# Kept steps of a four-layer graph network: twelve gathered tiles and four fetched tiles in a chunk of sixteen

## The chip, the cores and the metric

The kernel runs on one core of a Trainium2 chip, in one launch. The metric is the time of that launch in device microseconds (us), the median of several runs. The core has five engines that run side by side and meet only in semaphores: TensorE (PE in the profile, with its weight loads as PEld), VectorE (DVE), ScalarE (ACT), GpSimd (POOL) and SyncE (SP, which here only issues DMAs). A profile is one execution of the same program, recorded by the chip.

## The reference

Four graph layers on 12,500 nodes with 16 features and 412,500 edges, each behind a layer norm and with a residual. The last layer makes a 16 x 16 matrix for each edge once, and uses it in four steps:

```python
w = _kernel_net(edge_attr, kW1, kb1, kW2, kb2, kW3, kb3).reshape(-1, LATENT, LATENT)
...
for i in range(DEPTH):                       # DEPTH = 4
    msg = jnp.einsum('ei,eio->eo', nodes[src], w)
    agg = jax.ops.segment_sum(msg, dst, num_segments=n)
    agg = agg * inv_deg
    nodes = jax.nn.gelu(agg + nodes @ root_W[i] + root_b[i])
```

The first step computes `w` and stores it in HBM; the other three, called the kept steps, load it back. What a kept step does for each edge is: take the row of 16 features of its source node (`nodes[src]`), multiply the edge's matrix by it, and sum the products of edges with the same destination.

## The kernel before

The edges are padded to 128 x 3232. A tile is 128 edges, one to a partition; a **chunk** is C = 16 tiles; there are 202 chunks, two to a turn of the loop. `edge_pass` runs one pass over all chunks, with a `kind`: "weighted" (first layer), "relational" (third), "kernel_net" (first step of the last layer) and "kernel_kept" (three times, depth 1 to 3). All engines have their own loop over the chunks, and each waits on semaphores for what it needs; nothing else sets the order.

A source row reaches the chunk in one of two ways. **Gathered**: GpSimd issues one indirect DMA a tile (`gather_chunk`, L601), which writes 128 rows of 16 numbers from the table in HBM to `got`. There are J0 = C - X such gathers a chunk. **Fetched**: for the last X tiles of a chunk, TensorE multiplies the table, split into three bfloat16 parts (`tparts`, 13 pieces of 128 places), by a matrix of ones and zeros (`place_hot`) that marks each edge's place; the result `in_place` is masked by VectorE (`picked`, L1018), multiplied by `fold` on TensorE (`in_row`, L787) and copied to `got` by VectorE (`fetch`, L1026). `place_hot` comes from ScalarE for nine of the 13 pieces (L949 `near`, then one L954) and from VectorE for four (L1011), two chunks ahead. X is 4 in the weighted and relational passes, 0 in kernel_net and 5 in the kept passes. XH is the number of PSUM banks over which the X x 128 columns are spread (two halves of 320 columns for X = 5, one of 512 for X = 4).

In a kept pass SP loads the chunk's matrices to `w_in` in four pieces of 512 KB, the broadcasts `place_b` and `range_b` of X x 128 numbers, and the gathers' indices, and stores the results. VectorE's order in a chunk is: four L1011 for the chunk after next; wait for all J0 gathers of this chunk; then product and reduction for four groups of four tiles, interleaved (product 0, product 1, reduction 0, product 2, and so on; L1077 and L1085), the copy of the fetched rows ahead of the first group that needs them; then a carry (L1110), the scan (L1118) that sums runs of the same destination, and `picked` for the next chunk. ScalarE turns the scan's result out (L939). GpSimd may be up to four chunks ahead of VectorE, for `got` has four buffers (RING).

The lines that decide where the copy stands:

```python
J0 = C - X
...
product(0)
for g in range(1, GROUPS):                   # GROUPS = 4, G = 4 tiles each
    if X and g == GROUPS - -(-X // G):
        fetch(k, b, r, c)
    product(g)
    reduce(g - 1)
...
reduce(GROUPS - 1)
```

Of the kernel before, what the change touches and what calls it, by code (L numbers as in the profile page):

```python
# [26 lines left out]
ACT = mybir.ActivationFunctionType  # L27
AX = mybir.AxisListType.X

# [77 lines left out]
def build(nc, a, out):  # L107
    with ExitStack() as ctx:
# [85 lines left out]
        layernorm(nc, SB)  # L194
        store_table(nc, h, table16)
        edge_pass(nc, a, SB, "weighted", table16)
        node_slots(nc, SB)
        collect(nc, SB, sums16, D)
# [13 lines left out]
        relation_rows(nc, SB)  # L212
        store_table(nc, rows, table32)
        edge_pass(nc, a, SB, "relational", table32)
        collect(nc, SB, sums32, 2 * D)
        sum_unsorted(nc, a, SB, sums32, 2 * D)
# [3 lines left out]
        for depth in range(DEPTH):  # L220
            root_rows(nc, SB, depth)
            store_table(nc, h, table16)
            edge_pass(nc, a, SB, "kernel_kept" if depth else "kernel_net", table16)
            collect(nc, SB, sums16, D)
            sum_unsorted(nc, a, SB, sums16, D)
            node_update_3(nc, SB, depth)
# [379 lines left out]
def edge_pass(nc, a, SB, kind, table):  # L606

    W = 32 if kind == "relational" else 16
    F = 32 if kind == "relational" else 16
    X = {"weighted": 4, "relational": 4, "kernel_net": 0, "kernel_kept": 5}[kind]  # L610
    FW = D + 1 if kind == "relational" else D
    fold = SB["fold_rel"] if kind == "relational" else SB["fold"]
    XH = -(-X // 4)
    XC = X * P // max(XH, 1)
    J0 = C - X
    XE = X * P
    copies = kind != "kernel_net"
# [4 lines left out]
    with ExitStack() as ctx:  # L622
        def sb(name, shape, dt=F32):
            return ctx.enter_context(nc.sbuf_tensor(unique(nc, name), shape, dt))
# [9 lines left out]
        outb = sb("outb", [P, HALVES, C, F])  # L634
        if X:
            tparts = sb("tparts", [P, PIECES, KT, P], BF16)
# [1542 lines left out]
```

## Time and profile before

| what | value |
|---|---|
| time, median of 3 runs | 25,828.9 us (25,825.0 to 25,868.2) |
| the profiled execution's own time | 25,832.3 us |
| its span, first to last instruction | 25,830.6 us |
| busy: TensorE / weight loads | 20,702 us (80%) / 13,218 us (51%) |
| busy: VectorE | 19,607 us (76%) |
| busy: GpSimd | 18,851 us (73%) |
| busy: ScalarE | 13,740 us (53%) |
| gathers L601, all passes | 14,746, busy 14,868 us, 1008 ns each |
| TensorE's granted clock, mean | 0.895 of full speed |
| first gather of the first kept pass, last gather of the third | 16,175 us, 25,626 us |

The busy shares are means over stages with different limits. The last layer's three kept passes are the last 37% of the span. In the views a line such as L601 is the line of the kernel; "idle before" is the engine's idle time ahead of those instructions with what ended it, and "issue" there is time in which the engine waited for nothing that the profile shows. TensorE's ends are modelled.

### The profile page before, as it was taken

What the parts mean: (1) busy time and instruction counts of PE and PEld (TensorE: products, weight loads), DVE (VectorE), ACT (ScalarE), POOL (GpSimd) and SP (SyncE); (2) the same over time, 40 slices, a digit from 0 to 9 for tenths busy, and PEclk for the clock granted to TensorE, in tenths of its full rate; (3) what the DMA queues carried; (4) which work ended last, traced back from release to release, by engine and by line L of the source; (5) the groups of instructions that cost most, each with busy time, mean ns of one, the idle gap of its engine ahead of it and who ended that gap; (6) DMA issues with size and microseconds to landing.
All of it is one profiled execution on the core that took longest, in us unless ns stands there. A gap on an engine that the chain in (4) does not pass through costs nothing. (4 is left out here: it accounts for less than half of the span.)

```text
span 25830.6 us, 410211 instructions
## 1 busy us (share of the span) xinstructions
PE 20702.1 (80%) x121460; PEld 13217.6 (51%) x122068; DVE 19607.1 (76%) x31791; ACT 13740.0 (53%) x14669; POOL 18851.4 (73%) x17471
## 2 busy tenths in 40 slices
PE   5777739999996888886888886888868888688886
PEld 2333326666664555553444443565645666456664
DVE  5555538888886999985777775888868888688886
ACT  4666611111112666661222221888868888588885
POOL 5777757777774766666777776777767777677776
PEclk9888869999998999997888887999989999899998
DMA  2222224555552222222333332666646666466664
GB/s 46 41 42 42 41 53 91 94 92 92 92 92 59 73 74 74 73 70 83 118 118 119 118 118 88 176 180 177 179 124 178 179 178 178 123 178 178 178 177 122
DMA packets 2180417, 2912.61 MB, mean 113 GB/s; under 512 B 949828, under 2 KB 1664914, under 8 KB 2152598
## 3 DMA queue, kind: packets, MB, share of 16 engines
q1 hardware_dynamic: 1249746, 2296.36, 29.8%
q0 software_dynamic: 785120, 164.87, 8.7%
q10 hardware_dynamic: 145440, 450.17, 4.6%
q8 instruction: 37, 0.61, 0.0%
q14 instruction: 74, 0.61, 0.0%
HBM read 2238.08 MB, written 671.60 MB: 113 GB/s over the span
## 5 line engine op out<-in xcount | busy, mean ns | idle before, releaser
L601 POOL DMA_INDIRECT got<-table,idx x14746 | 14867.9, 1008 | 5499.1 <-issue 4437.5
L778 PE MATMUL in_place<-place_hot,tparts 128*128 128x320 bf16 (+1 forms) x62800 | 11074.7, 336 | 2561.5 <-ACT place_hot L954 2528.6
L778 PEld LDWEIGHTS in_place<-place_hot,tparts 128*128 128x128 bf16 x63408 | 6400.8, 103 | 6635.8 <-ACT place_hot L954 2854.7
L949 ACT ACTIVATE near<-place_b,far_lanes 128x640 bf16<-128x640 f16 (+1 forms) x9180 | 6302.8, 771 | 214.5 <-DMA place_b<-place_row 214.0
L1085 DVE TENSOR_REDUCE msg<-prod 128x64 f32<-128x1024 f32 x4040 | 4905.6, 1214 | 103.2
L954 ACT ACTIVATE place_hot<-near,one 128x5760 bf16<-128x5760 bf16 (+1 forms) x1020 | 4805.9, 4712 | 33.2
L1458 POOL DMA_INDIRECT added<-rows,add_idx x2020 | 3320.4, 1644 | 956.4 <-issue 867.8
L1077 DVE TENSOR_TENSOR prod<-w_in,got 128x1024 f32<-128x1024 f32 x2424 | 2912.9, 1221 | 672.9 <-DMA got<-table,idx 558.5
L1501 PE MATMUL acc<-hot,spread 128*128 128x392 bf16 x14544 | 2848.5, 353 | 0.0
L939 ACT ACTIVATE outb<-run 128x256 f32<-128x256 f32 (+1 forms) x1010 | 741.5, 734 | 3522.6 <-DVEq L1122 3522.6
L1501 PEld LDWEIGHTS acc<-hot,spread 128*128 128x128 bf16 x14544 | 1497.8, 106 | 1022.2 <-issue 259.4
L890 ACT ACTIVATE h<-h1p,b 128x512 f32<-128x512 f32 x808 | 544.3, 686 | 2681.3 <-DVE wcopy L1070 2543.3
L830 PE MATMUL wmat<-k,h 128*128 128x256 f32 x6464 | 1689.8, 412 | 0.0
L830 PEld LDWEIGHTS wmat<-k,h 128*128 128x128 f32 x6464 | 1349.0, 209 | 568.9 <-issue 366.5
L1070 DVE TENSOR_TENSOR wcopy<-wmat,b 128x1024 f32<-128x1024 f32 x808 | 988.6, 1223 | 819.6 <-PE wmat L830 722.5
L865 PE MATMUL h2p<-h,k 128*128 128x512 f32 x1616 | 1103.3, 770 | 587.9 <-ACT h L890 587.9
L1011 DVE TENSOR_SCALAR place_hot<-place_b,lanes 128x640 bf16<-128x640 f16 (+1 forms) x4080 | 1398.1, 404 | 13.3 <-DMA place_b<-place_row 13.3
L830 PE MATMUL wmat<-wrel,onehot 90*128 90x256 bf16 x9696 | 1195.4, 273 | 48.9 <-DVE prod L1077 44.8
L1018 DVE SCALAR_TENSOR_TENSOR picked<-range_b,range_col,in_place 128x640 f32<-128x640 f16 (+1 forms) x1015 | 839.6, 827 | 409.3 <-DVE run L1118 302.4
L1571 ACT ACTIVATE act_msg<-msg 128x256 f32<-128x256 f32 x202 | 77.4, 383 | 1984.6 <-PE msg L1491 1984.6
L830 PEld LDWEIGHTS wmat<-wrel,onehot 90*128 90x128 bf16 x9696 | 931.9, 98 | 386.6 <-DVE prod L1077 140.8
L1491 PEld LDWEIGHTS msg<-w_msg,tmp 128*128 128x128 f32 x6464 | 885.8, 206 | 469.2 <-DVE tmp L1617 419.6
(253 smaller groups left out, 18485.5 us busy)
## 6 DMA issues: line engine op xcount, KB each, us to landing
w_in<-kept SPq DMA_DIRECT2D x2424, 512.0 KB, 3.3
kept<-wcopy ACTq DMA_DIRECT2D x808, 512.0 KB, 2.7
got<-table,idx POOLq DMA_INDIRECT x14746
attr<-in_edge_attr SPq DMA_DIRECT2D x202, 1024.0 KB
sums<-outb SPq DMA_DIRECT2D x1010, 128.0 KB
rows<-in_src_row SPq DMA_DIRECT2D x202, 640.0 KB
place_b<-place_row SPq DMA_DIRECT2D x612, 160.0 KB
range_b<-range_row SPq DMA_DIRECT2D x609, 160.0 KB
```

Source lines behind the costliest of these rows:

```text
L601: pool.indirect_dma_start(out=dst[:, j * width:(j + 1) * width], out_offset=None, in_=table, in_offset=bass.IndirectOffsetOnAxis(ap=idx[:, ...
L778: mm = pe.matmul(in_place[b][:, h, :], tparts[:, s, t, :], place_hot[:, b, t, h * XC:(h + 1) * XC], start=(t == 0 and s == 0), stop=(t == ...
L830: mm = pe.matmul(wmat[s2][:, j * DD:(j + 1) * DD], weights[:, j * P:(j + 1) * P], moving, start=(m == 0), stop=(m == len(moving_parts) - 1))
L865: pe.matmul(h2p[n % 2][:, :], SB["k2"][:, :], h1[:, n % 2, :], start=True, stop=True).then_inc(S["h2_made"], 1)
L949: act.activation(near[:, t, :], place_b[:, b, :], ACT.Abs, bias=SB["far_lanes"][:, t:t + 1]).then_inc(S["near_made"], 1)
L954: act.activation(place_hot[:, b, 0:ACT_HOTS, :], near[:, :, :], ACT.Relu, bias=SB["one"][:, 0:1], scale=-1.0).then_inc(S["hot_by_act"], 1)
L1011: ins = dve.tensor_scalar(place_hot[:, b, t, :], place_b[:, b, :], SB["lanes"][:, t:t + 1], None, ALU.is_equal)
L1070: dve.tensor_tensor(wcopy[:, g, :].rearrange("p (j d) -> p j d", j=G), wmat[g % 2][:, :].rearrange("p (j d) -> p j d", j=G), bcast(SB["b3" ...
L1077: dve.tensor_tensor(prod[:, g % 2, :].rearrange("p (j o i) -> p j o i", j=G, o=D), w.rearrange("p (j o i) -> p j o i", j=G, o=D), bcast(ro ...
L1085: c.step(dve.tensor_reduce(msg[:, b, 0:D, g * G:(g + 1) * G].rearrange("p o j -> p j o"), prod[:, g % 2, :].rearrange("p (j o i) -> p j o ...
L1458: pool.indirect_dma_start(out=SB["added"][y], out_offset=bass.IndirectOffsetOnAxis(ap=add_idx[:, b, y:y + 1], axis=0), in_=add_rows[:, b, ...
L1501: mm = pe.matmul(acc[c][:, 0:RCOLS], spread[:, b, j, s, :], hot[:, b, j, c * RCOLS:(c + 1) * RCOLS], start=False, stop=False, skip_group_c ...
```

## The change

One number: X of the kept passes goes from 5 to 4.

```diff
-    X = {"weighted": 4, "relational": 4, "kernel_net": 0, "kernel_kept": 5}[kind]
+    X = {"weighted": 4, "relational": 4, "kernel_net": 0, "kernel_kept": 4}[kind]
```

So J0 is 12 in place of 11, X x 128 is 512 columns in place of 640, XH is 1 in place of 2, and the group ahead of which the copy stands, GROUPS minus X / G rounded up, is 3 in place of 2. The other passes are as before.

On GpSimd, at the start of a kept pass (the four chunks written out, then the loop of four chunks; `got` are the gathered rows, `idx` their indices):

```order
 L754 UNCONDITIONAL_BRANCH
-L601 DMA got<-table,idx 128x16 x44
+L601 DMA got<-table,idx 128x16 x48
 L591 UNCONDITIONAL_BRANCH
 L760 ISA
```

Four chunks hold 48 gathers in place of 44; nothing else on this engine differs.

On VectorE, in the first chunk of a kept pass, from the first two products on (`prod` are the products, `msg` their sums):

```order
 L1077 TENSOR_TENSOR prod<-w_in,got 128x1024 x2
 L1085 TENSOR_REDUCE msg<-prod 128x4x16
-L1026 COPY got<-in_row_14519 128x80
-L1077 TENSOR_TENSOR prod<-w_in,got 128x1024
-L1085 TENSOR_REDUCE msg<-prod 128x4x16
+L1077 TENSOR_TENSOR prod<-w_in,got 128x1024
+L1085 TENSOR_REDUCE msg<-prod 128x4x16
+L1026 COPY got<-in_row_14519 128x64
 L1077 TENSOR_TENSOR prod<-w_in,got 128x1024
 L1085 TENSOR_REDUCE msg<-prod 128x4x16 x2
```

The copy of the fetched rows moved from ahead of the third product to ahead of the fourth, and is 64 wide in place of 80.

## Rows read from the trace of the kernel before

**Rows 1.** Busy time by stretch; weighted pass, then first kept pass.
```profile
core 0: us, PE busy (x) PEld busy (x) DVE busy (x) ACT busy (x) POOL busy (x), PEclk, DMA share, GB/s
600.00:3200.00 2600.00, 1983.02 (x10433) 1003.09 (x10600) 1475.14 (x6918) 1768.66 (x2023) 1984.10 (x2022) 0.87 0.22 41
...
16400.00:19100.00 2700.00, 2310.32 (x16002) 1633.93 (x16000) 2322.78 (x2905) 2261.00 (x2178) 2090.78 (x1999) 0.93 0.62 179
```

**Rows 2.** Line L601 over the kept passes: idle before it, us, times.
```profile
  issue: 2030.8, 6663
```

**Rows 3.** Line L601, 16,400 to 19,100 us: ns min/median/max; who waited, times.
```profile
L601 POOL DMA_INDIRECT got<-table,idx x1999: 940/944/2002, 16399.2 to 19098.8; - x200
...
  DVE prod L1077: 169.3, 84
```

**Rows 4.** Groups of instructions, 16,400 to 19,100 us: busy us, mean ns, idle.
```profile
L601 POOL DMA_INDIRECT got<-table,idx x1999 | 2091.6, 1046 | 609.3 <-issue 609.3
```

**Rows 5.** Timeline of GpSimd in the first kept pass: start us, duration us.
```profile
17365.91 1.97 POOL L601 DMA_INDIRECT got<-table,idx  x1 [0.30 <-issue]
...
17369.43 1.24 POOL L601 DMA_INDIRECT got<-table,idx  x1 [0.31 <-issue]
17370.97 0.94 POOL L601 DMA_INDIRECT got<-table,idx  x1 [0.30 <-issue]
...
17375.96 0.94 POOL L601 DMA_INDIRECT got<-table,idx  x1 [0.30 <-issue]
17377.21 0.94 POOL L601 DMA_INDIRECT got<-table,idx  x1 [0.30 <-issue]
```

**Rows 6.** Timeline of VectorE, the same chunk; equal neighbours are merged (x2).
```profile
17364.71 2.35 DVE L1077 TENSOR_TENSOR prod<-w_in,got 128x1024 f32<-128x1024 f32 x2
17366.98 1.20 DVE L1085 TENSOR_REDUCE msg<-prod 128x64 f32<-128x1024 f32 x1
17368.22 0.24 DVE L1026 COPY got<-in_row 128x80 f32<-128x80 f32 x1
17368.62 1.23 DVE L1077 TENSOR_TENSOR prod<-w_in,got 128x1024 f32<-128x1024 f32 x1 [0.16 <-DVE got L1026]
17369.76 1.22 DVE L1085 TENSOR_REDUCE msg<-prod 128x64 f32<-128x1024 f32 x1
17371.01 1.23 DVE L1077 TENSOR_TENSOR prod<-w_in,got 128x1024 f32<-128x1024 f32 x1
...
17377.16 1.44 DVE L1011 TENSOR_SCALAR place_hot<-place_b,lanes 128x640 bf16<-128x640 f16 x4
17378.76 2.36 DVE L1077 TENSOR_TENSOR prod<-w_in,got 128x1024 f32<-128x1024 f32 x2 [0.17 <-DMA got<-table,idx]
```

**Rows 7.** Timeline, last gather and its product, ends of passes one and two.
```profile
19175.90 0.94 POOL L601 DMA_INDIRECT got<-table,idx  x1 [0.30 <-issue]
...
19178.21 2.36 DVE L1077 TENSOR_TENSOR prod<-w_in,got 128x1024 f32<-128x1024 f32 x2 [1.21 <-DMA got<-table,idx]
...
22397.67 0.94 POOL L601 DMA_INDIRECT got<-table,idx  x1 [0.30 <-issue]
...
22400.10 2.36 DVE L1077 TENSOR_TENSOR prod<-w_in,got 128x1024 f32<-128x1024 f32 x2 [0.25 <-DMA got<-table,idx]
```

**Rows 8.** Timeline of the weighted pass, GpSimd and VectorE.
```profile
2058.43 0.95 POOL L601 DMA_INDIRECT got<-table,idx  x1 [0.30 <-issue]
...
2060.79 0.59 DVE L1041 TENSOR_TENSOR msg<-got,attr 128x256 f32<-128x256 f32 x1 [6.02 <-DMA got<-table,idx]
2060.93 1.23 POOL L601 DMA_INDIRECT got<-table,idx  x1 [0.30 <-issue]
...
2063.69 1.28 DVE L1011 TENSOR_SCALAR place_hot<-place_b,lanes 128x512 bf16<-128x512 f16 x4
2063.78 1.06 POOL L601 DMA_INDIRECT got<-table,idx  x1 [0.30 <-issue]
```

**Rows 9.** Timeline of SP's queue, first kept pass.
```profile
17377.83 0.36 SPq L740 DMA_DIRECT2D sums<-outb  x1
```

## The prediction

> **What bounds the kernel now.** I read the stretches of the steady state first. In the stretch 16,400 to 19,100 us, which lies in the first of the three kept passes, no engine is busy for the whole time: GpSimd shows 2090.8 of 2700 us, VectorE 2322.8, ScalarE 2261.0 [rows 1]. The busy share does not name the bound here, the waits do. The three kept passes hold 3 x 202 x 11 = 6666 gathers, and 6663 of them began about 0.30 us after the one before, with "issue" as the reason [rows 2]; the three left over are the first of each pass. So GpSimd never waits for a buffer or for another engine: it is the pace. VectorE waits for gathers (169.3 us in 84 chunks of 182 in that stretch) [rows 3]. The chain that ended last holds only the final addition on VectorE and says nothing of the passes.
>
> The pace of a chunk is therefore 11 gathers and what stretches them. 1999 gathers in 2700 us [rows 1] are 1.351 us each, 14.86 us for 11. A gather takes 0.944 us at the median but up to 2.0 [rows 3], with a mean of 1046 ns [rows 4]; undisturbed ones start 0.944 + 0.305 = 1.249 us apart (17,375.96, 17,377.21) [rows 5]. So the chunk is 11 x 1.249 = 13.74 us undisturbed and 11 x (1.046 - 0.944) = 1.12 us of stretch, 14.86 in all.
>
> **What stretches a gather.** The chunk at 17,364 us shows it. VectorE's L1077 multiplies the kept matrices by the gathered rows, both in SBUF. Two of these products start at 17,364.71 and, since the reduction stands 2.27 us after the first and 1.14 after a lone product, at about 17,365.85 [rows 6]. The gather that starts at 17,365.91, 0.06 us into the second, takes 1.97 us and ends at 17,367.88, which is 2.03 after that product's start. The gather at 17,369.43, 0.81 into the product of 17,368.62, takes 1.24 and ends 2.05 after its start. The gather at 17,370.97, 0.04 ahead of the product of 17,371.01, takes 0.94 [rows 5, 6]. So the rule that I use, worked out from these rows, is: **a gather that starts from about 0.05 to 1.1 us into a product ends 2.04 us after the product's start, and the next begins at 2.345**; one that starts just ahead of it goes free. GpSimd's and VectorE's cycles decide how many of four products catch a gather, and how deep.
>
> **The change part by part.** Removed: on TensorE 78 products of 320 columns a chunk become 39 of 512, and five small fetch products become four; on ScalarE the `near` and `place_hot` instructions shrink from 640 to 512 columns and on VectorE `place_hot`, `picked` and the copy shrink too. Worth nothing by itself: these engines wait for VectorE, VectorE for GpSimd. Cover for all of it is GpSimd's chunk: the weighted pass has the forms that the kept passes get, and they run there at 12 x 2600/2022 = 15.43 us a chunk with TensorE busy 1983 and ScalarE 1769 of 2600 us [rows 1], so they fit into what follows. VectorE's own loop is 17,364.71 to 17,378.59 (its product of 17,378.76 less a wait of 0.17), 13.9 us [rows 6], and shorter after the change. SP's broadcasts shrink from 160 to 128 KB, hidden as well; SP's sequence and its waits keep their order.
>
> Added: one gather a chunk on the engine that is the pace. Undisturbed that is 1.249 us, and 12 x 1.249 = 14.99 us a chunk, already 0.13 above the present 14.86.
>
> Moved: the copy L1026 on VectorE goes from ahead of the third product to ahead of the fourth. It takes with it the 0.40 us from its start to the product's (17,368.22 to 17,368.62) [rows 6]. The third product comes 0.40 us earlier, and the fourth stays where it was. VectorE adds no wait; the copy's own wait for TensorE's rows comes one product and one reduction later, so it is safer than now. This is the step that I think costs most, by phase.
>
> With 14.99 us or more of gathers a chunk and VectorE's loop under 13.9, VectorE will wait for the last gather in every chunk, so the first product starts a fixed landing time L after that gather's end. The last chunk of the first pass shows L: gather end 19,176.84, product 19,178.21, 1.37 us; that of the second pass 22,398.61 to 22,400.10, 1.49 us [rows 7]. The weighted pass, whose VectorE waits in each chunk of a gather loop of the same twelve, shows 2,059.38 to 2,060.79, 1.41 us [rows 8]. I take 1.40, with the ends 1.35 and 1.50. The gathers of the next chunk go on meanwhile, at 0.30 and 1.55 after that end (2,060.93 [rows 8]), so the second of them starts 1.55 - 1.40 = 0.15 us into the first product.
>
> Now the rule, in us from the first product's start:
> First product: the gather at 0.15 would end at 1.09 and ends at 2.04. Stretch 0.95. (Ends: L = 1.35 gives 0.90, L = 1.50 gives 1.05.)
> Next gathers at 2.345 and 3.59. Third product: 2.27 + 1.25 (a reduction to what follows it: 17,369.76 to 17,371.01 [rows 6]) = 3.52, now without the copy's 0.40. The gather at 3.59 is 0.07 into it and ends at 5.56 in place of 4.53. Stretch 1.03. In the kernel before this product stood at 3.91 and the gather at 3.59 passed ahead of it.
> Next gathers at 5.865 and 7.11. Fourth product: 3.52 + 1.14 + 1.25 + 0.38 (copy) = 6.29. The gather at 7.11 is 0.82 into it and ends at 8.33 in place of 8.06. Stretch 0.27.
> A smaller hold: in the weighted pass the gather at 2,063.78, 0.09 into the first of four L1011, takes 1.06, 0.12 more [rows 8]; in the kept pass the one at 17,377.21, 0.05 into that instruction, goes free [rows 5, 6]. Going on from 8.63 by 1.249, a gather comes at 12.38. The first L1011 stands 17,377.16 - 17,364.71 = 12.45 after the first product, less some 0.15 for the narrower `picked` and copy, so the gather comes within 0.1 us of it. Between 0 and 0.13 I take 0.06.
>
> Together 2.25 + 0.06 = 2.31 us a chunk in place of 1.12. The chunk is 14.99 + 2.31 = 17.30 us in place of 14.86. Three passes of 202 chunks are 606, so 606 x 2.44 = 1479 us. Off this come some 30 us for one chunk in twenty with L at 1.50 or over, in which the second product catches the gather and the third none (1.2 in place of 2.3), and some 30 for the first ten chunks of each pass, where VectorE is still behind and no landing sets the phase: **+1420**. The profiled execution took 25,832.3 us (span 25,830.6 and 1.7 around it) and the median of the runs is 25,828.9, so I predict 25,829 + 1420 = **27,250 us**.
>
> **Rivals.**
> A. The third product misses. The margin is 0.07 us, against one row caught at 0.06 and one free at -0.04. If the gather at 3.59 goes free, the stretch is 0.95 and 0.05 at the fourth product, 1.0 us; the chunk is 15.99, +1.13, +685, 26,510 us. For it speaks only the thinness.
> B. The landing takes longer beside 2 MB of `w_in` a chunk than in the rows above. The chunk at 17,378.76 shows it: its last gather ended at 17,376.90, L = 1.86, with SP's `sums` issued at 17,377.83, while it landed [rows 5, 6, 9]; and the 84 waits are 2.0 us on average [rows 3], so that landings of 2.5 us and more occur. With L = 1.6 the second product catches the gather in place of the first, some 1.0 + 0.15 us, 16.2 a chunk, 26,630 us; with L = 1.86 the first stretch is 0.16 and the others stay, 1.46, 26,790 us; with L = 2.6 the phase is that of 1.35 again, a gather period later, and the forecast stands. Against it: that `sums` stands 13.1 us after the product of 17,364.71 [rows 6, 9], and at 17.3 us a chunk the last gather ends 15.9 after the product, well clear of it.
> C. The stretch belongs to a gather and not to its phase: 12 x 1.351 = 16.21, +1.35, +818, 26,650 us. The gather at 0.944 beside one of 1.97 speaks against it.
> D. The bound is elsewhere and the change is **not slower**: TensorE's and ScalarE's ring sets 14.86, and with less work there the chunk falls to VectorE's 13.9 or less, 606 x -1.0 = -600, 25,230 us. It decides from the point where twelve gathers fit into 14.86 us, 1.238 us apart; undisturbed ones stand at 1.249, and none waited for a buffer [rows 2]. So even with no stretch the time is +80 us.
> E. L1011 holds GpSimd for its whole run of four, 1.44 us without a break [rows 6], in place of for one instruction's rest. The gather at 12.38 would then be stretched by up to 1.2 us in place of 0.06: 606 x 1.14 = +690, 27,940 us. The weighted row with 0.12 [rows 8] speaks against it.
> The Trainium skill, page "SBUF — State Buffer", section "Who interferes with whom", says that a VectorE instruction with two SBUF inputs contends with a GpSimd instruction that reads SBUF, that `tensor_scalar` in a two-port mode contends too, and that the later to issue is held until the other is finished. The rows on L1077 and, more weakly, on L1011 agree; that a product held by an earlier gather would be late as well they don't show, since the product of 17,371.01 began 0.04 us into a gather and stood 1.25 after its reduction like any other [rows 5, 6].
>
> **How the numbers follow.** Forecast (three collisions in most chunks; its own range 27,000 to 27,350) 0.62; A 0.12; B with its mixtures 0.14; C 0.07; no stretch at all, 25,910, 0.02; D 0.01; E 0.02. The range, 26,520 to 27,350, reaches down to A's price and takes in B and C; A's lower half, no stretch, D and E are left out, about 0.15 with what falls past the ends. Its upper end has 1.05 for 0.95 and 0.13 for 0.06 in the sum, 606 x 0.17 = 100 us. A measurement of this kernel tells 0.2%, 52 us, from no change: faster 0.01, same 0.02, slower 0.97.
>
> **What would show it.** In the kernel after: GpSimd's gathers still 0.30 us apart, 7272 of them; a pass some 470 us longer; the mean gather near 1.13 us in place of 1.046; in a chunk stretched gathers of about 1.9, 1.97 and 1.2 us at the first, third and fourth product; VectorE waiting for the landing in every chunk, some 3 us. It is wrong if the mean gather stays near 1.05 us (C), if the one at the third product is 0.94 (A), if the first collision sits on the second product (B), or if a gather waits for anything but issue (D).

## The result and the profile after

The changed kernel takes 27,167.9 us (median of 8 runs, 27,146 to 27,197), the kernel before 25,836.3 (8 runs): a ratio of **1.051, 95% interval 1.050 to 1.053**, 1332 us slower. The forecast was 27,250.

The profiled execution of the changed kernel has a span of 27,175.8 us. First GpSimd's gathers over the three kept passes (ns least/median/most, first and last start, then its idle time and who waited), which answer to [rows 2, 3]:

```profile
L601 POOL DMA_INDIRECT got<-table,idx x7272: 940/945/2487, 16182.4 to 26971.2; - x197
...
  issue: 2215.2, 7269
  DMA idx<-in_src: 218.3, 3
...
  DVE prod L1077: 2085.4, 602
```

7269 of 7272 gathers still begin 0.30 us after the one before has ended: GpSimd is the pace as it was. From the first gather to the last it is 10,788.8 us in place of 9450.6 (16,175.0 to 25,625.6), and that difference, 1338 us, is the change; the first gather of the first kept pass starts 7 us later than before. VectorE now waits for the landing, the time from the end of a chunk's last gather until its rows are there, in 602 of 606 chunks.

Busy time by stretch and groups of instructions, changed kernel, 16,400 to 19,400 us of the first kept pass; they answer to [rows 1, 4]:

```profile
16400.00:19400.00 3000.00, 2038.61 (x8114) 896.65 (x8289) 2210.53 (x2822) 1855.48 (x2119) 2355.54 (x2115) 0.83 0.54 153
```

```profile
L601 POOL DMA_INDIRECT got<-table,idx x2115 | 2355.6, 1114 | 644.6 <-issue 644.6
L778 PE MATMUL in_place<-place_hot,tparts 128*128 128x512 bf16 x6698 | 1898.2, 444 | 926.5 <-DVEq L1027 911.9 <-issue 6.5
...
L1077 DVE TENSOR_TENSOR prod<-w_in,got 128x1024 f32<-128x1024 f32 x704 | 848.1, 1225 | 629.8 <-DMA got<-table,idx 595.9 <-DVE got L1026 27.9
```

2115 gathers in 3000 us are 1.418 us each, 17.02 us for twelve (14.86 for eleven before). The mean gather went from 1046 to 1114 ns, so the stretch of a chunk, the time by which its gathers take longer than undisturbed ones, is 12 x (1.114 - 0.944) = 2.04 us in place of 1.12. TensorE, ScalarE and VectorE are all less busy a microsecond than before. TensorE has a wait that it had not: 911.9 us on L1027, the copy of the fetched rows, which now stands one product later. It costs nothing here, since the gathers go on without a wait.

One chunk of the changed kernel, GpSimd's timeline and then VectorE's (start us, duration us), which answer to [rows 5] and [rows 6]:

```profile
17508.45 0.94 POOL L601 DMA_INDIRECT got<-table,idx  x1 [0.30 <-issue]
17509.69 0.94 POOL L601 DMA_INDIRECT got<-table,idx  x1 [0.30 <-issue]
17510.94 1.95 POOL L601 DMA_INDIRECT got<-table,idx  x1 [0.30 <-issue]
17513.19 0.94 POOL L601 DMA_INDIRECT got<-table,idx  x1 [0.30 <-issue]
17514.44 1.97 POOL L601 DMA_INDIRECT got<-table,idx  x1 [0.30 <-issue]
17516.71 0.94 POOL L601 DMA_INDIRECT got<-table,idx  x1 [0.30 <-issue]
17517.96 1.23 POOL L601 DMA_INDIRECT got<-table,idx  x1 [0.30 <-issue]
```

```profile
17510.85 2.36 DVE L1077 TENSOR_TENSOR prod<-w_in,got 128x1024 f32<-128x1024 f32 x2 [3.84 <-DMA got<-table,idx]
17513.12 1.22 DVE L1085 TENSOR_REDUCE msg<-prod 128x64 f32<-128x1024 f32 x1
17514.37 1.23 DVE L1077 TENSOR_TENSOR prod<-w_in,got 128x1024 f32<-128x1024 f32 x1
...
17516.76 0.23 DVE L1026 COPY got<-in_row 128x64 f32<-128x64 f32 x1
17517.15 1.23 DVE L1077 TENSOR_TENSOR prod<-w_in,got 128x1024 f32<-128x1024 f32 x1 [0.16 <-DVE got L1026]
```

Three gathers are held, at the first, third and fourth product: 0.09 us into the first (1.95 us long), 0.07 into the third (1.97), 0.81 into the fourth (1.23). Each ends 2.03 to 2.04 us after its product's start. The chunk's last gather is the one at 17,508.45; it ends at 17,509.39 and the product starts 1.46 later.

This is the strong pattern, and not the only one. Sorted by the products at which a gather was held, and by how long at the first, the chunks of the three passes fall into four kinds (worked out from the timelines of GpSimd and VectorE; the first four chunks and the last of each pass are left out):

| held at product | chunks of 591 | chunk, us | stretch, us |
|---|---|---|---|
| first (by 0.80 us or more), third, fourth | 405 | 17.41 | 2.41 |
| first (by 0.32 us or less), third, fourth | 53 | 16.42 | 1.61 |
| second, fourth | 100 | 16.44 | 1.40 |
| third, fourth | 33 | 16.30 | 1.42 |

The first kind is called strong here, the other three mild. The 186 mild chunks take 16.41 us on the mean and none over 17; the three passes hold 72, 25 and 89 of them.

### The profile page after: what moved, and what is told of

Same layout as the page of the kernel before. It is cut to its first block and busy times, and to the rows that moved or that the text cites. A ratio compares the mean times of both kernels' runs of the same rounds, so it can differ in the third digit from the quotient of the medians.

```text
span 27175.8 us, 360222 instructions
## 1 busy us (share of the span) xinstructions
PE 20027.0 (74%) x95858; PEld 10856.9 (40%) x97075; DVE 19468.7 (72%) x31791; ACT 12563.8 (46%) x14669; POOL 20024.3 (74%) x18077
## 5 line engine op out<-in xcount | busy, mean ns | idle before, releaser
L601 POOL DMA_INDIRECT got<-table,idx x15352 | 16034.6, 1044 | 5681.4 <-issue 4623.1
L778 PE MATMUL in_place<-place_hot,tparts 128*128 128x512 bf16 x38413 | 10446.6, 427 | 4455.1 <-DVEq L1027 3152.0
L778 PEld LDWEIGHTS in_place<-place_hot,tparts 128*128 128x128 bf16 x39630 | 4164.7, 109 | 10035.0 <-issue 4547.6
L949 ACT ACTIVATE near<-place_b,far_lanes 128x512 bf16<-128x512 f16 x9180 | 5713.5, 707 | 215.0 <-DMA place_b<-place_row 214.5
L1077 DVE TENSOR_TENSOR prod<-w_in,got 128x1024 f32<-128x1024 f32 x2424 | 2919.6, 1225 | 2201.9 <-DMA got<-table,idx 2085.4
L954 ACT ACTIVATE place_hot<-near,one 128x4608 bf16<-128x4608 bf16 x1020 | 4218.2, 4135 | 33.2
L1011 DVE TENSOR_SCALAR place_hot<-place_b,lanes 128x512 bf16<-128x512 f16 x4080 | 1314.4, 385 | 13.6 <-DMA place_b<-place_row 13.6
L1491 PE MATMUL msg<-w_msg,tmp 128*128 128x16 f32 x6464 | 860.0, 266 | 324.5 <-DVE tmp L1617 324.4
L1018 DVE SCALAR_TENSOR_TENSOR picked<-range_b,range_col,in_place 128x512 f32<-128x512 f16 x1015 | 758.6, 747 | 396.3 <-DVE run L1118 304.0
```

Source lines behind the costliest of these rows:

```text
L601: pool.indirect_dma_start(out=dst[:, j * width:(j + 1) * width], out_offset=None, in_=table, in_offset=bass.IndirectOffsetOnAxis(ap=idx[:, ...
L778: mm = pe.matmul(in_place[b][:, h, :], tparts[:, s, t, :], place_hot[:, b, t, h * XC:(h + 1) * XC], start=(t == 0 and s == 0), stop=(t == ...
L949: act.activation(near[:, t, :], place_b[:, b, :], ACT.Abs, bias=SB["far_lanes"][:, t:t + 1]).then_inc(S["near_made"], 1)
L954: act.activation(place_hot[:, b, 0:ACT_HOTS, :], near[:, :, :], ACT.Relu, bias=SB["one"][:, 0:1], scale=-1.0).then_inc(S["hot_by_act"], 1)
L1011: ins = dve.tensor_scalar(place_hot[:, b, t, :], place_b[:, b, :], SB["lanes"][:, t:t + 1], None, ALU.is_equal)
L1077: dve.tensor_tensor(prod[:, g % 2, :].rearrange("p (j o i) -> p j o i", j=G, o=D), w.rearrange("p (j o i) -> p j o i", j=G, o=D), bcast(ro ...
```

## The experiments

The theory: a gather that starts inside one of VectorE's products is held until the product lets go, so what a chunk costs is the undisturbed gathers, 1.25 us each, and the holds, which the phase of GpSimd's and VectorE's cycles decides; the copy's new place makes the phase bad. The rivals: the stretch belongs to a gather or to the traffic, whatever the phase; or another engine matters.

### The copy back at its old place

```diff
-                            if X and g == GROUPS - -(-X // G):
+                            if X and g == (2 if kind == "kernel_kept" else GROUPS - -(-X // G)):
```

> The changed kernel with one thing undone: the copy of the fetched rows stands ahead of the third product again, as in the kernel before; twelve gathers stay. Phase theory (a gather that starts inside a product is held until 2.04 us after the product's start): the third product moves 0.38 us later, the gather at 3.59 us passes ahead of it, and after it the gathers catch it some 0.9 us deep (0.2 us of stretch) and pass ahead of the fourth. Stretch a chunk about 1.0 us in place of 2.0, mean gather near 1.03 us, a chunk 16.1 us, whole time about 26,580 us (26,480 to 26,700). Rival (the added gather costs what a gather costs, its stretch belongs to the gather and not to the copy's place): no difference, 27,170 us.

Measured: 26,495.8 us, 1.025 of the kernel before (1.022 to 1.028). Groups of instructions of this run, 16,400 to 19,000 us, then a chunk of it on GpSimd and on VectorE:

```profile
L601 POOL DMA_INDIRECT got<-table,idx x1958 | 2004.7, 1024 | 596.7 <-issue 596.7
```

```profile
17522.04 1.54 POOL L601 DMA_INDIRECT got<-table,idx  x1 [0.30 <-issue]
17523.88 0.94 POOL L601 DMA_INDIRECT got<-table,idx  x1 [0.30 <-issue]
17525.13 0.94 POOL L601 DMA_INDIRECT got<-table,idx  x1 [0.30 <-issue]
17526.38 1.11 POOL L601 DMA_INDIRECT got<-table,idx  x1 [0.30 <-issue]
17527.80 0.95 POOL L601 DMA_INDIRECT got<-table,idx  x1 [0.30 <-issue]
```

```profile
17521.54 2.36 DVE L1077 TENSOR_TENSOR prod<-w_in,got 128x1024 f32<-128x1024 f32 x2 [2.18 <-DMA got<-table,idx]
...
17525.07 0.22 DVE L1026 COPY got<-in_row 128x64 f32<-128x64 f32 x1
17525.45 1.23 DVE L1077 TENSOR_TENSOR prod<-w_in,got 128x1024 f32<-128x1024 f32 x1 [0.16 <-DVE got L1026]
17526.59 1.22 DVE L1085 TENSOR_REDUCE msg<-prod 128x64 f32<-128x1024 f32 x1
17527.84 1.23 DVE L1077 TENSOR_TENSOR prod<-w_in,got 128x1024 f32<-128x1024 f32 x1
```

The first product holds the gather at 17,522.04, 0.50 us into it, by 0.60. The gather at 17,525.13 now starts 0.32 us ahead of the third product and goes free; the next is 0.93 into it and loses 0.17; the fourth product, 0.04 after a gather's start, holds nobody. The stretch is 12 x 0.080 = 0.96 us a chunk. Over the three passes the holds at the third and fourth product fall from 1.13 to 0.19 us a chunk, while those at the first two go from 0.84 to 0.76 (worked out from the timelines). So 27,168 - 26,496 = **672 us, half of the loss, come from the place of one copy of 0.22 us**, with the same instructions on every engine. The other 660 us are the added gather's 757 less what the stretch lies below the kernel before's, 606 x (1.14 - 0.98) = 97. The rival expected no difference. The time is in the expected range, 84 us below the value given.

### Extra work ahead of the first product

```diff
+                        if kind == "kernel_kept":
+                            c.step(dve.tensor_copy(late[:, :], got[:, r, 0:D]))
```

> The changed kernel with pure extra work: a small copy on VectorE between the wait for the gathers and the first product, some 0.3 us a chunk, result unused. Phase theory: the first product starts 0.3 us later after the landing, so the gather that it caught 0.1 us deep starts ahead of it and the second product catches it, after which the third is missed; or the product catches it 0.9 us deep. Stretch a chunk about 1.3 us in place of 2.0: with more work the kernel is faster, about 26,790 us (26,650 to 27,000). Rival (stretch is no matter of phase): 27,170 us or, if VectorE's loop matters, up to 180 us more.

Measured: 26,864.6 us (1.039 of before, 1.036 to 1.042). VectorE does one instruction more a chunk, and the kernel is 303 us faster than the changed one. Its gathers, 16,400 to 19,000 us:

```profile
L601 POOL DMA_INDIRECT got<-table,idx x1880 | 2029.4, 1079 | 572.8 <-issue 572.8
```

The mean gather fell from 1114 to 1079 ns, a stretch of 1.62 us where 1.3 was expected. In 451 of 591 chunks the first product still holds a gather, by 0.20 us in place of the 0.96 of a strong chunk, and no chunk takes over 17 us. The third product's 1.03 stays in 547: a held gather ends 2.04 us after the first product's start however deep it began, so the gathers behind it stand where they stood. The time is in the expected range, 75 us above the value given.

### The products' second operand from PSUM

With the changed kernel's twelve gathers and with the eleven of before: VectorE copies the gathered rows to PSUM first, and the products read them there. The copy of the fetched rows goes to `rows_p` too.

```diff
+            rows_p = ps("rows_p", [P, 512])[:, 0:C * W]
...
+                        if kind == "kernel_kept":
+                            c.step(dve.tensor_copy(rows_p[:, 0:J0 * W], got[:, r, 0:J0 * W]))
+                            rows_v = rows_p[:, :].rearrange("p (j f) -> p j f", f=W)
```

> The changed kernel, in which VectorE first copies the chunk's gathered rows to PSUM and the products read them there, so that a product has one operand in SBUF; the same four products of the same size at the same cadence, one more instruction on VectorE. Theory (GpSimd is held by the products' second SBUF operand): all stretch at the products goes, the mean gather falls to about 0.95 us, and what is left is twelve gathers 1.25 us apart, 15.1 us a chunk, about 25,960 us (25,900 to 26,080). Rival (the stretch comes from DMA traffic or from VectorE being busy at all): stretch stays near 2 us, 27,100 us or more.

> The kernel before (eleven gathers, five fetched tiles) with the same copy to PSUM by VectorE. Theory: eleven gathers without holds are 13.74 us, so VectorE becomes the pace with its 13.9 us loop and some 0.55 us for the copy: 14.4 us a chunk, GpSimd then waits for buffers, about 25,560 us (25,400 to 25,750), 1% faster than before. Rival (holds are not what makes the 14.86 us): 26,100 us or more, the kernel before and its longer VectorE loop.

Measured: 26,013.5 us with twelve gathers (1.0065 of before, 1.004 to 1.009), 25,431.4 with eleven (0.984, 0.981 to 0.987). Groups of instructions, 16,400 to 19,000 us, twelve gathers:

```profile
L601 POOL DMA_INDIRECT got<-table,idx x2057 | 1974.0, 960 | 626.9 <-issue 626.9
...
L1081 DVE TENSOR_TENSOR prod<-w_in,rows_p 128x1024 f32<-128x1024 f32 x685 | 820.8, 1219 | 43.6 <-DVE rows_p L1027 27.3
...
L1059 DVE COPY rows_p<-got 128x192 f32<-128x192 f32 x171 | 61.0, 357 | 198.7 <-DMA got<-table,idx 198.2
```

A chunk has as many products as before, as long as before (1219 ns against 1225), and the mean gather is 960 ns in place of 1114: the stretch went from 2.04 to 0.19 us a chunk. The phase is not the reason: over the three passes 1189 gathers start 0.05 to 1.0 us into a product, and none is stretched; in the changed kernel all 1629 are (worked out from the timelines). So it was the second operand in SBUF, and neither VectorE's being busy nor the traffic, which loads and stores the same a chunk. The Trainium skill, page "SBUF — State Buffer", section "Who interferes with whom", says that a VectorE instruction with at most one SBUF input, outside the two-port modes, does not contend with GpSimd; these rows, with 960 ns a gather, agree.

With eleven gathers, the same stretch:

```profile
L601 POOL DMA_INDIRECT got<-table,idx x2030 | 1962.3, 967 | 637.7 <-issue 635.0 <-DVEq L1110 2.7
```

GpSimd waits for buffers for the first time (29 times in three passes), so GpSimd and VectorE are now about even. The run stayed below the 14.4 us a chunk that I gave it: 2600 / 2030 x 11 = 14.09.

### The same copy on ScalarE

In each chunk of a kept pass ScalarE makes the copy first and then its other instructions in their old order; `rows_p` has two halves, one for each of two chunks.

```diff
+                    def take_rows(k, r, q, b):
+                        act.wait_ge(got_in[r], (q + 1) * (16 * J0))
+                        act.activation(rows_p[:, b, 0:J0 * W], got[:, r, 0:J0 * W], ACT.Copy).then_inc(S["rows_made"], 1)
...
-                        dve.wait_ge(got_in[r], (q + 1) * (16 * J0))
+                        dve.wait_ge(S["rows_made"], k + 1)
```

> The kernel before (eleven gathers, five fetched) with the gathered rows copied to PSUM by ScalarE, so that VectorE's loop keeps its 13.9 us and the products hold GpSimd no more. Theory: GpSimd 11 x 1.249 = 13.74 us and some 0.1 of small holds, VectorE 13.9, ScalarE about 13.5: a chunk of 13.9 to 14.2 us, about 25,330 us (25,200 to 25,500), faster than the copy on VectorE (25,431). Rival: ScalarE, which must copy at the landing and then make the next marks, becomes the pace, 14.5 us or more, 25,600 us.

> The changed kernel (twelve gathers, four fetched) with the same copy on ScalarE. Theory: GpSimd is the pace at 12 x 1.249 us and small holds, 15.1 us a chunk, about 25,980 us (25,900 to 26,080), the same as with the copy on VectorE (26,014): with no holds the added gather costs its own 1.25 us a chunk against the eleven of the run beside it. Rival: the change's lighter ScalarE and TensorE are worth something once the holds are gone: 25,800 us or less.

Measured: **25,302.3 us with eleven gathers, 0.9795 of the kernel before (0.978 to 0.981)**: the fastest of all versions here. With twelve, 26,050.2 (1.008, 1.006 to 1.010). The groups of the gathers, 16,400 to 19,000 us, eleven and then twelve:

```profile
L601 POOL DMA_INDIRECT got<-table,idx x2042 | 1935.2, 948 | 638.1 <-issue 609.9 <-DVEq L1126 28.1
```

```profile
L601 POOL DMA_INDIRECT got<-table,idx x2055 | 1973.7, 960 | 626.2 <-issue 626.2
```

With the products' holds gone from both, the two runs differ by 748 us, 1.23 us a chunk. That is near the added gather's undisturbed 1.249, but it is not that gather alone. With twelve, the small holds that are left (at the scan and at `place_hot`) come to 0.21 us a chunk against 0.04. With eleven, GpSimd waits for buffers 105 times in the three passes (76.9 us in all), and from a pass's last gather to the next pass's first it takes 247 us in place of 219: VectorE is further behind, and the gathers are no longer the only pace. With twelve gathers, of which all but three follow at 0.30 us, the change's lighter TensorE and ScalarE give nothing back.

### A smaller store

The forecast had one chunk in twenty in a milder pattern; the changed kernel has 186 of 591. In its trace the landing goes with the time from SP's issue of the results' store to the end of the last gather. SP's queue and GpSimd and VectorE of the changed kernel, in a strong chunk (the rows above hold its gather of 17,508.45 and product of 17,510.85) and in a mild one:

```profile
17506.36 0.35 SPq L740 DMA_DIRECT2D sums<-outb  x1
```

```profile
18100.85 0.36 SPq L740 DMA_DIRECT2D sums<-outb  x1
```

```profile
18101.64 0.94 POOL L601 DMA_INDIRECT got<-table,idx  x1 [0.30 <-issue]
18102.89 0.94 POOL L601 DMA_INDIRECT got<-table,idx  x1 [0.30 <-issue]
18104.14 0.94 POOL L601 DMA_INDIRECT got<-table,idx  x1 [0.30 <-issue]
18105.39 1.09 POOL L601 DMA_INDIRECT got<-table,idx  x1 [0.30 <-issue]
```

```profile
18104.43 2.36 DVE L1077 TENSOR_TENSOR prod<-w_in,got 128x1024 f32<-128x1024 f32 x2 [2.98 <-DMA got<-table,idx]
```

In the strong one the last gather ends 17,509.39 - 17,506.36 = 3.03 us after the store's issue and lands in 1.46 us; in the mild one it ends 18,102.58 - 18,100.85 = 1.73 after and takes 1.85. The product then comes so late that the next gather is 0.96 into it and loses 0.15 only. A mild chunk is a microsecond shorter, so that the next one's last gather again ends close behind the store. So the mild state feeds itself, though not without fail: 129 of the 186 mild chunks are followed by another, and 57 of 402 strong ones by a mild one.

The spread is wide. Of the 153 chunks whose last gather ends 1.65 to 1.9 us after the store's issue the landing takes 1.62 us at the median, and 1.39 to 1.83 in eight of ten; of the 268 that end 2.93 to 3.1 after it 1.42, and 1.34 to 1.54. The two figures of the expectation below, 1.3 to 1.5 and 1.7 to 2.0, are too far apart.

```diff
-                    sp.dma_start(sums_v[:, bass.ts(k, C * F)], outb[:, b, :, :].rearrange("p j f -> p (j f)")).then_inc(stored[b], 16)
+                    if kind == "kernel_kept":
+                        sp.dma_start(sums_v[:, bass.ds(k * (C * F), F)], outb[:, b, 0, :]).then_inc(stored[b], 16)
...
```

> The changed kernel, in whose kept passes SP stores only one tile's results of a chunk in place of sixteen (8 KB in place of 128 KB); so it leaves out 15 of 16 stores of the messages' sums, everything else runs as it does. In the changed kernel's trace a landing takes 1.3 to 1.5 us where the last gather ends some 3 us after the store was issued and 1.7 to 2.0 where it ends 1.8 after, and in the second case the stretch is mild and the next chunk is again 1.8 after. Theory (the store's traffic makes the landing long, and the landing the mild chunks): chunks with a first collision at the first product rise from 73% to over 90%, the chunk from 17.04 to about 17.2 us, and the kernel with less traffic is slower, about 27,270 us (27,210 to 27,340). Rival (the landings spread by the 2 MB of matrices a chunk or by chance): 27,170 us as before, a quarter of the chunks mild.

Measured: 27,302.3 us, 1.057 of before (1.056 to 1.059), slower than the changed kernel by 134 us with 120 KB less to store in each chunk. Its gathers, 16,400 to 19,000 us:

```profile
L601 POOL DMA_INDIRECT got<-table,idx x1798 | 2053.8, 1142 | 547.9 <-issue 547.9
```

572 of 591 chunks of the three passes are now strong, at 17.37 us. The 18 whose last gather ends 1.65 to 1.9 us after the store's issue land in 1.37 us at the median, in place of the 1.62 at the same distance with the whole store. So the store's traffic makes the landings longer, and these make most of the mild chunks.

## Why the prediction was right, and where not

**The bound** was GpSimd's gathers, and it stayed there: 0.30 us between all but three.

**The rule of the hold** carried over unchanged: of the 1629 gathers that start 0.05 to 1.0 us into a product all but one end 2.02 to 2.06 us after the product's start. With the second operand in PSUM none is held, so it was that operand.

**The added gather**: forecast 1.249 us a chunk undisturbed, 757 us for 606. The changed kernel's gathers stand 0.944 + 0.305 apart where nothing holds them, as before. The 748 us between the two runs with the copy on ScalarE agree with that only by terms that cancel (small holds against waits for buffers and VectorE's delay).

**The moved copy**: forecast the third product caught at 0.07 us and 1.03 of stretch, the fourth at 0.82 and 0.27. Measured in the chunk above 0.07 and 1.03, and 0.81 and 0.29. Rival A (the margin of 0.07 fails, the third product holds nobody, 26,510 us) did not come: in 491 of 591 chunks the margin held. In the 100 chunks that did miss the third product the second one holds a gather, which A did not have.

**The step that was mis-sized** is the one of the sum which took off 30 us "for one chunk in twenty with L at 1.50 or over", and behind it the landing time L taken as fixed at 1.40, with ends of 1.35 and 1.50. L ran from 1.26 to 2.03 us, and 186 of 591 chunks were mild, with 1.47 of stretch in place of 2.41: 186 x 0.94 = 175 us. These are the chunks of rival B, which has their prices (16.2 us a chunk with L = 1.6, and a first stretch of 0.16 with L = 1.86), and which I dismissed because at 17.3 us a chunk the last gather ends well clear of the store. That holds for a strong chunk after a strong one; after a mild one it does not, and even clear of the store one strong chunk in seven was followed by a mild one. I had the landing's dependence on the store in a row and used it for one phase only.

**Smaller terms** went the other way. The small hold of L1011 was put at 0.06 us between ends of 0 and 0.13; a strong chunk has 0.14 us outside the products, 0.12 at L1011 and 0.02 at the scan, and with the 0.29 at the fourth product its stretch is 2.41 in place of 2.31, 606 x 0.10 = 61 us. The 30 us for the first chunks of each pass came to 6 only. The three together, -145 + 61 + 24 = -60 us, are most of the 82 us between 27,250 and 27,168; 12 more lie in the stretch of the kernel before, taken as 1.12 us from the first pass where it is 1.14 over all three. So the time came out closer than its largest error, because the others went against it.

**Rivals.** C (a fixed stretch a gather) falls with the copy's place: the same twelve gathers take 1024 or 1114 ns each. D (the bound elsewhere) falls: TensorE and ScalarE lost work, and all gathers but three follow at 0.30 us. E (held for the whole run of L1011, 27,940 us) falls: 0.12 us, not 1.2. B was the part that came true, in 186 of 591 chunks.

## What to carry to other kernels

Where one engine is the pace, look at what stretches its instructions, not only at how many there are: here eleven gathers carried 1.1 us of holds, and taking the operand that caused them out of SBUF was worth 532 us (ScalarE's copy, eleven gathers), while the other split of the tiles that was tried cost 1332. A stretch that depends on phase can be worked out from one chunk's timeline before the change: write down both engines' cycles from the point where one waits for the other, and see which starts fall inside which instructions; then let the feedback run for several chunks, not one. And the place of a short instruction can matter far more than its length: a copy of 0.22 us cost 1.1 us a turn two places later.

## What the runs showed that I had not expected

- A gather's landing depends on a 128 KB store on another queue: 1.42 us at the median when its gather ended 3 us after the store's issue, 1.62 when it ended 1.65 to 1.9 after, and 1.37 at that distance with 8 KB to store. The passes then have two kinds of chunk, 17.41 and 16.41 us, of which each is mostly followed by its like.
- Less work made it slower, and more work faster, both against the changed kernel: 120 KB less of store a chunk +134 us, one more VectorE instruction a chunk -303 us.
- The edge of the hold is sharp. A product that begins 0.04 us after a gather's start neither holds the gather nor is held by it, in the run with the copy at its old place as in [rows 5, 6]; a gather that starts 0.05 us into a product is held by 1.05 us. And the hold goes one way: in the changed kernel 912 of the 2424 products begin 0.03 to 0.9 us after the start of a gather that still runs, and none of them takes over 1.23 us.
- The kernel before has two kinds of chunk as well, which the forecast read as one mean of 14.86 us: 312 of 603 hold at the second and third product and take 15.68 us, 262 at the first and third and take 13.90 (worked out from the timelines; the last chunk of each pass is left out).
